# Differential attention on one core: the output stage with centred values, in part inside the last attention group

## The diff under test

The mean over a head's values is linear in the values, so the weights `WV` are centred per head once (three DVE instructions in the first block) and the output has no mean left to subtract. The third block goes; its work moves to the end of the second. The turns of 12 of the 16 tiles are placed on PE after the steps from `FIRST_TURN` on, the step (the 134th of 144) at which the last of the row maxima has been issued; they write into the PSUM of the maxima (`S1`), and DVE divides, subtracts, squares and sums these 12 tiles there. One root and one reciprocal serve the 12 tiles, one more the last 4. `y` lies in the place of the first batch's values. After the last step come the four other turns, the turns back and the projections, which alternate between two PSUM banks; POOL scales 7 pairs, DVE the last. The factor `1 - LAMBDA_INIT` goes into `Wc` on POOL during group 0, and `Wc` is loaded early. The load of the expert weights (`load_next`) is issued after the last score tile rather than in the third block.

```diff
+                    chain.link(nc.vector.reduce_sum(wv_mean[:], heads, AX.X))
+                    chain.link(nc.vector.tensor_scalar(wv_mean[:], wv_mean[:], 1.0 / 16, None, ALU.mult))
+                    nc.vector.tensor_tensor(WVC[:].rearrange("p (h v) -> p h v", h=H), heads,
+                                            wv_mean[:].unsqueeze(2).to_broadcast([P, H, 16]), ALU.subtract)\
+                      .then_inc(wv_centred, 1)
...
+            EARLY = 12
...
+            TP = [S1[:, t].rearrange("p a f -> p (a f)") for t in range(2)]
+            YT = [S2[:, b] for b in range(2)]
+            OC = [S2[:, 2], PV[:]]
...
+            FIRST_TURN = slots_upto.index(len(slots))
...
+                    sp.wait_ge(s2_done, G * N2 * U)
+                    load_next(sp)
...
+                    def turn(t):                                    # PE
+                        if t < 2:
+                            pe.wait_ge(s1_free, len(slots))
+                        else:
+                            pe.wait_ge(tp_free, t - 1)
+                        if t >= 8:
+                            pe.wait_ge(pv_free, 2 * G - 1 if t < 12 else 2 * G)
+                        b, qb = divmod(t, KB)
+                        for hp in range(8):
+                            last = nc.tensor.transpose(TP[t % 2][:, hp * P:(hp + 1) * P],
+                                                       OT[:, b * 8 + hp, qb * P:(qb + 1) * P], ident[:])
+                        last.then_inc(tp_done, 1)
...
                         for m in ahead:
                             max_slot(m)
+                        if 0 <= n - FIRST_TURN < EARLY:
+                            turn(n - FIRST_TURN)
+
+                    turn(12)
+                    turn(13)
+                    turn_back(0)
+                    turn_back(1)
+                    project(0)
+                    turn(14)
+                    turn_back(2)
+                    project(1)
+                    turn(15)
+                    for p in range(3, NP):
+                        turn_back(p)
+                        project(p - 1)
+                    project(NP - 1)
...
+                    def deviation(lo, hi):                          # ACT
+                        act.wait_ge(var_ready, hi)
+                        nc.scalar.activation(sd[:, lo:hi], var[:, lo:hi], ACT.Sqrt, scale=1.0 / 16, bias=eps[:])\
+                          .then_inc(sd_ready, 1)
...
+                    deviation(0, EARLY)
                     sums_out(G - 1, 1)
+                    back_copy(0)
+                    back_copy(1)
+                    square(12)
...
+                    def divide(t):                                  # DVE
+                        b = t % 2
+                        sums = TP[b].rearrange("p (k h a v) -> p k h a v", k=8, h=2, a=2)
+                        dve.wait_ge(tp_done, t + 1)
+                        chain.link(nc.vector.reciprocal(rd[:, b], sums[:, :, :, :, 16]))
+                        chain.link(nc.vector.tensor_tensor(rd[:, b, :, :, 1], rd[:, b, :, :, 1], lam_b, ALU.mult))
+                        for a, out in ((1, y2[:, b]), (0, y[:, t])):
+                            last = nc.vector.tensor_tensor(out, sums[:, :, :, a, 0:16],
+                                                           rd[:, b, :, :, a].unsqueeze(3).to_broadcast([P, 8, 2, 16]), ALU.mult)
+                        last.then_inc(tp_free, 1)
+                        dve.wait_ge(tp_free, t + 1)
+                        last = nc.vector.tensor_tensor(y[:, t], y[:, t], y2[:, b], ALU.subtract)
...
+                    def variance(t):
+                        if t >= EARLY:
+                            dve.wait_ge(sq_ready, t - EARLY + 1)
+                        else:
...
+                            chain.link(nc.vector.tensor_tensor(sq[:, t % 2], y[:, t], y[:, t], ALU.mult))
+                        nc.vector.reduce_sum(var[:, t].rearrange("p (k h) -> p k h", h=2), sq[:, t % 2], AX.X)\
+                          .then_inc(var_ready, 1)
...
+                    for t in range(EARLY):
+                        divide(t)
+                        variance(t)
+                    reciprocals(1, 0, EARLY)
+                    divide(12)
+                    divide(13)
+                    variance(12)
+                    add(0)
...
```

More of the change, by code:

```diff
@@ L180, in diff_attention @@
             WV = c2.enter_context(nc.sbuf_tensor("a_WV", [P, 2 * P], F32))
+            WVC = c2.enter_context(nc.sbuf_tensor("a_WVC", [P, 2 * P], F32))
+            wv_mean = c2.enter_context(nc.sbuf_tensor("a_wv_mean", [P, H], F32))
+            wv_centred = nc.alloc_semaphore("a_wv_centred")
             LQ = c2.enter_context(nc.sbuf_tensor("a_LQ", [P, 4, H, HS], F32))
@@ L252, in _ @@
                             pe.wait_ge(v_free, t - 1)
-                        nc.tensor.matmul(pv[:, t % 2, 0:2 * P], XNT[:, t * P:(t + 1) * P], WV[:],
+                        if t == 0:
+                            pe.wait_ge(wv_centred, 1)
+                        nc.tensor.matmul(pv[:, t % 2, 0:2 * P], XNT[:, t * P:(t + 1) * P], WVC[:],
                                          start=True, stop=True).then_inc(v_ready, 1)
@@ L276, in _ @@
                                           W[:].rearrange("p i (h d) -> p i d h", h=H)).then_inc(w_turned, 1)
+                    heads = WV[:].rearrange("p (h v) -> p h v", h=H)
+                    chain.link(nc.vector.reduce_sum(wv_mean[:], heads, AX.X))
[3 more added lines that the diff above has]
+                      .then_inc(wv_centred, 1)
                     nc.vector.tensor_tensor(lp[:, 0], LQ[:, 0], LQ[:, 1], ALU.mult)
@@ L339, in diff_attention, with sb2 @@
             PV = c2.enter_context(nc.psum_tensor("PV", [P, 512], F32))
+            def sb2(name, shape, dt=F32):
+                return c2.enter_context(nc.sbuf_tensor(name, shape, dt))
+            NP = NT // 2
+            EARLY = 12
+            WC, eps = sb2("WC", [P, 2, P]), sb2("c_eps", [P, 1])
+            rd = sb2("rd", [P, 2, 8, 2, 2])
+            y = VP[:, 0:G // 2].rearrange("p g k h v -> p (g k h v)").rearrange("p (t k h v) -> p t k h v", t=NT, k=8, h=2)
+            y2, sq = sb2("y2", [P, 2, 8, 2, 16]), sb2("sq", [P, 2, 8, 2, 16])
+            var, sd, rs = (sb2(n, [P, NT, 16]) for n in ("var", "sd", "rs"))
+            yn, ynT = sb2("yn", [P, 2, 2, 16, 16]), sb2("ynT", [P, 2, 4, P])
+            TP = [S1[:, t].rearrange("p a f -> p (a f)") for t in range(2)]
+            YT = [S2[:, b] for b in range(2)]
+            OC = [S2[:, 2], PV[:]]
+            (wc_loaded, wc_scaled, eps_set, c_step, tp_done, tp_free, y_ready, sq_ready, var_ready, sd_ready, rs_ready,
+             yn_ready, yn_last, yt_done, ynt_ready, oc_done, x_added) = map(
+                s2, ("wc_loaded", "wc_scaled", "c_eps_set", "c_step", "tp_done", "tp_free", "c_y", "c_sq", "c_var", "c_sd",
+                     "c_rs", "yn_ready", "yn_last", "yt_done", "ynt_ready", "oc_done", "x_added"))
             const_s, s1_done, s1_free, m_rows, m_part, mdve = map(
@@ L417, in _ @@
                     sp.wait_ge(parts_stored[1], NSTORED)
+                    sp.dma_start(WC[:], io["Wc"].rearrange("(k p) n -> p k n", p=P)).then_inc(wc_loaded, 16)
                     m_store(0)
@@ L511, in value_step, with turn_back, project @@
                             ins.then_inc(pv_done, 1)
+                    def turn(t):
[10 more added lines that the diff above has]
+                        last.then_inc(tp_done, 1)
+                    def turn_back(p):
+                        if p == 0:
+                            pe.wait_ge(exp_done, G * N2 * U)
+                        if p == NP - 1:
+                            pe.wait_ge(yn_last, 1)
+                        else:
+                            pe.wait_ge(yn_ready, p + 1)
+                        if p >= 2:
+                            pe.wait_ge(ynt_ready, p - 1)
+                        rows = yn[:, p % 2].rearrange("p t h v -> p (t h v)")
+                        for j in range(4):
+                            last = nc.tensor.transpose(YT[p % 2][:, j * P:(j + 1) * P], rows[:, j * P:(j + 1) * P], ident[:])
+                        last.then_inc(yt_done, 1)
+                    def project(p):
+                        pe.wait_ge(ynt_ready, p + 1)
+                        if p == 0:
+                            pe.wait_ge(wc_scaled, 1)
+                        if p == 1:
+                            pe.wait_ge(pv_free, 2 * G)
+                        if p >= 2:
+                            pe.wait_ge(x_added, p - 1)
+                        for t in range(2):
+                            for k in range(2):
+                                last = nc.tensor.matmul(OC[p % 2][:, t * P:(t + 1) * P], ynT[:, p % 2, 2 * t + k], WC[:, k],
+                                                        start=(k == 0), stop=(k == 1))
+                        last.then_inc(oc_done, 1)
                     pe.wait_ge(const_s, 1)
```

(127 more changed lines are left out.)

## What the kernel has to compute

```python
def _L0_attn_a_ref(x, Wq1, Wq2, Wk1, Wk2, Wv, Wc, lq1, lk1, lq2, lk2):   # x: 2 x 1024 x 128, already normalised
    ...
    v = (x @ Wv).reshape(Bx, Tx, H, 2 * hs)          # 16 heads of 16 values
    ...
    a1 = jax.nn.softmax(att1, axis=-1)               # both causal
    a2 = jax.nn.softmax(att2, axis=-1)
    ...
    att = a1 - lam_full[None, :, None, None] * a2
    y = jnp.einsum('bhqk,bkhd->bqhd', att, v)
    mu = jnp.mean(y, axis=-1, keepdims=True)         # over the 16 values of a head
    var = jnp.mean(jnp.square(y - mu), axis=-1, keepdims=True)
    y = (y - mu) / jnp.sqrt(var + LN_EPS)
    y = y * (1.0 - LAMBDA_INIT)
    y = y.reshape(Bx, Tx, 2 * C)
    return y @ Wc                                    # 2048 x 256 by 256 x 128, added to x
```

## Where the time went without the edit

| what | value |
|---|---|
| time, median of 3 runs | 1239.27 us (1233.19 to 1239.36) |
| profiled execution: time, span | 1238.11 us, 1236.4 us |
| granted PE clock, mean of the span | 0.897 |
| PE busy in the span | 1035.5 us (84%) |
| DVE / ACT / POOL busy | 754.9 / 728.6 / 441.0 us |

### Its profile

The page is one execution under the profiler, slowest core; times in us unless marked ns, Lnnn a source line. Parts: engine busy times, 40 slices in busy tenths (PEclk is TensorE's granted clock), DMA queues, the critical chain, the costliest instruction groups (busy, mean ns, idle before and its releaser), DMA issues. The chain is left out here.

```text
span 1236.4 us, 26242 instructions
## 1 busy us (share of the span) xinstructions
PE 1035.5 (84%) x9956; PEld 716.9 (58%) x9956; DVE 754.9 (61%) x1514; ACT 728.6 (59%) x1457; POOL 441.0 (36%) x574
## 2 busy tenths in 40 slices
PE   5259999998999987565899748999999999659994
PEld 3113333333333334455899735787888878559993
DVE  6288989888888861968233253556556555553333
ACT  5207888887888785221566445576666766226663
POOL 5301212211221122530677303445444444226661
PEclk9658999999999998765899958899999999759997
DMA  3520101100110002403111112110111100101113
GB/s 91 187 64 20 36 28 34 48 28 28 35 46 28 28 2 81 130 1 103 44 49 47 43 56 95 47 69 36 69 55 50 69 35 35 33 19 47 48 44 118
DMA packets 40395, 65.73 MB, mean 53 GB/s; under 512 B 10000, under 2 KB 21008, under 8 KB 38224
## 3 DMA queue, kind: packets, MB, share of 16 engines
q1 hardware_dynamic: 34128, 51.72, 12.9%
q0 software_dynamic: 4992, 10.23, 2.9%
q10 hardware_dynamic: 1152, 2.10, 0.5%
HBM read 48.91 MB, written 14.68 MB: 51 GB/s over the span
## 5 line engine op out<-in xcount | busy, mean ns | idle before, releaser
L551 ACT ACTIVATE PB<-S 128x512 f32<-128x512 f32 x576 | 310.2, 598 | 119.8 <-PE S L474 116.5
L592 DVE TENSOR_REDUCE mx<-S 128x2 f32<-128x1024 f32 (+1 forms) x192 | 207.3, 1127 | 21.2 <-PE S L460 21.0
L566 POOL TENSOR_SCALAR_AFFINE_SELECT PB<-PB 128x512 f32<-128x512 f32 x128 | 78.9, 634 | 362.4 <-ACT PB L551 362.4
L507 PE MATMUL PV<-PB,VP 128*32 128x256 f32 (+2 forms) x2560 | 180.7, 369 | 18.0 <-ACT OT L541 17.0
L1193 DVE TENSOR_TENSOR m_hs<-m_gs,m_UP 128x512 f32<-128x512 f32 x78 | 53.6, 687 | 158.5 <-ACT m_gs L1053 156.4
L460 PE MATMUL S<-W 48*128 48x512 bf16 (+3 forms) x640 | 97.6, 337 | 36.5 <-DVE mx L571 22.0
L474 PE MATMUL S<-W 50*128 50x512 bf16 (+3 forms) x768 | 121.8, 328 | 1.0
L914 POOL DMA_INDIRECT m_xs<-xn_rows,m_source x78 | 75.4, 967 | 81.3 <-DVE m_source L1168 58.2
L507 PEld LDWEIGHTS PV<-PB,VP 128*32 128x32 f32 x2560 | 53.7, 108 | 87.1 <-issue 55.3
L460 PEld LDWEIGHTS S<-W 48*128 48x128 bf16 x640 | 27.2, 96 | 127.6 <-issue 46.4
L1059 ACT ACTIVATE m_wgu<-W 128x1024 f32 x78 | 82.5, 1058 | 30.2 <-DVE m_etab L1173 28.9
(11 more groups left out here) (244 smaller groups left out, 1913.0 us busy)
## 6 DMA issues: line engine op xcount, KB each, us to landing
d_LQ<-l_rows SPq DMA_DIRECT2D x16, 1024.0 KB, 4.6
W<-qk_parts SPq DMA_DIRECT2D x224, 32.0 KB
qk_parts<-OT SPq DMA_DIRECT2D x24, 256.0 KB
W<-qk_parts SPq DMA_DIRECT2D x32, 96.0 KB
W<-qk_parts SPq DMA_DIRECT2D x32, 64.0 KB
W<-in_L_ffn_w_gate SPq DMA_DIRECT2D x1, 2048.0 KB, 9.9
W<-in_L_ffn_w_up SPq DMA_DIRECT2D x1, 2048.0 KB, 15.2
xn_rows<-m_XN SPq DMA_DIRECT2D x8, 256.0 KB, 2.3
```

The costliest lines, as they stand in the source:

```text
L507: ins = nc.tensor.matmul(PV[32 * u:32 * u + 32, shift + col:shift + end], VP[:, g, kb, u // 2, :], PB[:, slot, col:end], start=(kb == 0 an ...
L551: nc.scalar.activation(PB[:, j % NPB, :], S2[:, j % 3, :], ACT.Exp, scale=SC).then_inc(exp_done, 1)
L566: nc.gpsimd.affine_select(out=tri, in_=tri, compare_op=ALU.is_ge, fill=0.0, base=0, pattern=[[0, U], [1, P]], channel_multiplier=-1).then_ ...
L592: nc.vector.reduce_max(mx[:, g % 2, c, :, heads[0], qb], S1[:, b, :, 0:w], AX.X)\
```

## Forecast, written ahead of the run

The prediction took the output stage, paced by DVE's chain of small instructions, to lie wholly on the path before the mixture of experts. Its sum, -69 + 11 + 28 + 1 = -29 us, gave 1210 us, between 1200 and 1221 us.

## Timing with the edit

New time over old: 0.9742, so faster.

The kernel after takes 1205.32 us (median of 8 runs, 1204.77 to 1208.81) against 1238.74 us before: a ratio of 0.9742, 95% interval [0.9727, 0.9757], 33 us less. The profiled execution spans 1204.7 us (before 1236.4).

What follows compares the result with a forecast made beforehand.

Steps and rivals of the forecast that it cites:

- The stage before as a term of 69 us: Output stage, last copy of sums to last addition: wholly on the path before the mixture of experts, 69.1 us.
- What sets the pace there before: Output stage before the change: DVE's long chain of small instructions sets the pace; PE is partly idle, ending at half clock.
- A turn finds little room on PE: Last attention steps: PE busy 9.20 of 10 us; 12 turns of 1.10 us, some 2 us hidden in waits, add 11 us.
- The 31.5 us in which DVE has nothing to do: Last steps of the attention: DVE idle for 31.5 us, where 12 of 16 turns and their division move.
- DVE's 2.7 us for a tile fit into a step of 3 us: Last attention steps: DVE's estimated work of about 2.7 us per tile fits steps that grow to about 3 us.
- The prediction's way to a slower kernel: DVE, sharing time with POOL's masks, needs 5 us a tile; group +35 us, half-clock tail 45 us: about 1250 us; slower 0.02.
- The tail of 28 us: Behind the last step: about 3 us of wait, 24 us of PE work, 1 us for the last addition; 28 us.
- Wait and PE's work: Behind the last step: twelfth variance, root and last copy about 3 us; then PE's turns, turns back and projections, 24 us.
- The 24 us expected of the mix: PE's work behind the last step: 18 us at full clock, 36 us at half clock; a mix of both expected, 24 us.
- Centring at 1 us early on: Early in the kernel: centring the weights costs 1 us.

## Looking back

### Why the prediction was right

The forecast was 1210 us, between 1200 and 1221 us, with 0.95 for faster. The measured 1205.3 us lies 5 us below it. Its sum was -69 for the stage that goes, +11 for a longer last group, +28 for what stays behind it and +1 early on. The traces have -69.7, +9.7, +27.2 and +2.4 us, and 1.2 us less in the rest of the program.

**The main cause.** DVE's division of 12 of 16 tiles now runs while PE and ACT finish the last attention group, in which DVE had nothing to do, and it is short enough for a step of that group because the mean over a head is gone from it. Runs show both halves. With the same 12 turns issued behind the last step the kernel took 1227.6 us, 22.3 us more. With the mean taken on DVE for each tile, and the turns left in the group, it took 1223.4 us, 18.0 us more. With both undone it took 1247.4 us, 42 us more than the change and 0.8% slower than before, so what is left of the change gains nothing without these two. It isn't shown that the rest costs 8 us: in that kernel DVE also subtracts the mean, 7.6 us for 16 tiles, which POOL did in the kernel before, and a mean left in part on POOL wasn't tried.

**The stage before as a term of 69 us: right.** From the last value matmul to the last addition it was 69.7 us, 27.2 us after.

**What sets the pace there before: right, but for a cause not seen.** The prediction put it down to DVE's long chain of small instructions. DVE was busy for over 9.6 of 10 us in three of the five windows from 490 to 540 us. The groups of its instructions in that stage before (busy us, mean ns, idle before) show more:

```profile
L740 DVE TENSOR_TENSOR rd<-rd,lam 128x16 f32<-128x16 f32 x16 | 7.0, 436 | 0.6
L753 DVE TENSOR_SCALAR rs<-rs 128x32 f32<-128x32 f32 x8 | 6.3, 786 | 0.3
...
L759 DVE TENSOR_SCALAR var<-var 128x32 f32<-128x32 f32 x8 | 4.2, 528 | 0.3
...
L765 DVE TENSOR_SCALAR mean<-mean 128x32 f32<-128x32 f32 x8 | 1.4, 181 | 0.3
```

Three instructions on the same 128x32 elements have means of 786, 528 and 181 ns. The short one ran while POOL was idle; the long ones end with POOL's instruction. At 0.18 us each the three long groups would have taken 5.7 us instead of 17.5, so by this estimate 11.8 of DVE's 50.3 us were waits for POOL. That such a wait costs time was tested: with the 12 turns behind the last step, one 128x512 subtraction on POOL for each tile, whose result nothing reads, cost 10.6 us (1238.2 against 1227.6 us). How much of the 33 us is due to the shorter waits wasn't measured apart. One more wait of that stage is not in the prediction: PE's first turn stood 3.28 us behind the load of `Wc`, which the change loads early.

```profile
487.32 6.64 PE L663 MATMUL TP<-ident,OT 128*128 128x128 f32 x32 [3.28 <-DMA WC<-in_L_attn_a_Wc]
```

No run undid the early load alone.

**A turn finds little room on PE: right, a little too dear.** 12 x 1.10 us less 2 us, so 11 us, were added; the group grew by 9.7 us. (The 31.5 us in which DVE has nothing to do were read too wide: 26.2 of them lie in the last group, the other 5.3 behind its last value matmul.) A step went from about 2.0 us, paced by the exponentials, to 2.99 us, paced by PE, which ends the wait of 0.92 us that ACT now has in each.

**DVE's 2.7 us for a tile fit into a step of 3 us: right, and the closest call.** A tile took 2.64 us with nothing beside it and about 2.7 in the group. The margin is about 0.3 us, and 0.1 us where POOL masks at the same time: with the mean added, 3.77 us, DVE set the pace and the kernel lost 18 us. The prediction's way to a slower kernel, DVE at 5 us a tile because it shares its time with POOL's masks, did exist, but small: a mask lengthened one product of a tile from 0.18 to 0.32 us, in four of twelve tiles. The prediction named the centring only for its cost of 1 us and gave it no price for what it takes away; it sat unspoken in the 2.7 us.

**The tail of 28 us: right in the sum, by two errors that cancelled.** Wait and PE's work were forecast as 3 and 25 us and measured as 5.0 and 22.3 us; that the sum came within 1 us is in part luck. The wait was to hold the twelfth variance, a root and the last copy. These took 3.7 us with their hand-overs; the other 1.28 us is a table load on ACT, for which the sum had no term and which began only when the twelfth variance was there. The copy stood behind it all. With the copy issued first PE waited 0.81 us instead of 4.97, and `X` was complete 3.5 us earlier counted from the last row maximum; the median, 1202.9 us, was 2.5 us lower.

For PE's work the prediction took 18 us at full clock, by the rows' own durations, and 36 us at half clock. The first is right; the second was too dear, for a projection of 2.07 against 1.13 us makes it 33. The 24 us expected of the mix stand for a mean clock of 0.75 without idle time. PE was busy for 19.5 of the 22.3 us, at a mean granted clock of 0.79: the mix was near, a little too dear. The low clock came right behind the wait: in the first 3.4 us after it the granted clock was 0.50, and two turns took 3.65 us; with the copy first they took 1.94 us at 1.00.

**The second bank,** part of the change's own description, is worth little: with one bank for all projections the kernel took 1207.4 us, 2.1 us more, with overlapping intervals.

**Centring at 1 us early on: not settled.** DVE's three instructions took 1.0 us there (0.41, 0.18 and 0.43 us). The start of the last group was 2.4 us later than before, but with the centring taken out of the first block it was as late in one trace (the last row maximum ended at 460.51 us, with it at 460.25). Over all traces the last row maximum's last instruction began between 457.6 and 460.2 us in three kernels without the centred weights, and between 460.0 and 462.2 us in five with them: kernels with the same first block differ there by more than the price that was looked for.

### What to carry to other kernels

An engine that is idle in the last stretch of one stage can take the start of the next stage's work, and the price is read from the engine that is busy there: count the added time on it for each step, and compare the moved chain with the longer step. The margin decides: 2.6 us in a step of 3.0 hid the work, 3.8 us didn't. Before counting an engine's instructions as its pace, compare the durations of equal instructions; a group whose mean is several times that of its twin is probably waiting for something, and moving the other engine's work away can be worth more than the instruction count says.

### What the runs showed of the hardware

DVE's instructions with two operands in SBUF waited for the end of a POOL instruction that was under way: the same 128x256 product took 0.43 us alone and 1.37 us beside it. So did `tensor_scalar` from SBUF to SBUF (0.18 us and up to 1.09 us). Reductions kept their time (0.67 us for 128x512, with POOL's instruction under way), and so did products with one operand in PSUM (0.41 to 0.43 us beside POOL's scaling in the kernel after). POOL's instruction was longer too where DVE's had begun first: 1.51 us, against 1.06 to 1.27 us for its 128x512 subtractions in the kernel before. The Trainium skill, "SBUF — State Buffer", section "Who interferes with whom", states this rule: a DVE instruction with two SBUF inputs contends with a GpSimd instruction that reads SBUF, the second to issue blocks until the first ends, and `tensor_reduce` never contends; these traces agree for the products and the reductions. The rule as told here doesn't speak of `tensor_scalar`, whose longer times only the traces show.

A table load on ACT, 1.28 us, began only after the twelfth variance where its root stood behind two waits in a row, and before that variance where one of the waits had been taken earlier; the last copy of sums stood ahead of the root there too, so which of the two moved the load isn't shown apart. The Trainium skill, "ScalarE: Activation LUTs", section "What ACT_TABLE_LOAD costs", gives about 1283 ns for the load, which agrees, and a drain of about 1380 ns beside it, which doesn't show here: the root began 0.01 us after the load had ended, and in the kernel with the copy first the load began 0.01 us after the copy had ended.
